# Rotary embedding of a grouped attention: the swap of neighbouring features by a VectorE shuffle instead of a TensorE permutation product

## The chip, the cores and the metric

The kernel runs on one core of a Trainium2 chip. The metric is the device time of one launch in microseconds (us), as a median of runs.

## The reference, cut to what matters

A small vision transformer: a patch embedding, a decay attention, a grouped-query attention with rotary embedding, a mixture of 16 experts, a ternary attention, and a mixture of 8 experts. It takes 16 images of 37 tokens with 192 features, in float32. The change touches the rotary embedding of the second attention alone (12 query heads and 3 key heads of 64 features):

```python
def apply_rope(t, cos, sin):
    B, S, H, _ = t.shape
    tr = t.reshape(B, S, H, HD // 2, 2)
    c = cos[None, :, None, :]
    s = sin[None, :, None, :]
    r0 = tr[..., 0] * c - tr[..., 1] * s
    r1 = tr[..., 0] * s + tr[..., 1] * c
    return jnp.stack([r0, r1], axis=-1).reshape(B, S, H, HD)
```

So each feature is multiplied by a cosine, and its neighbour (0 with 1, 2 with 3, ...) by a signed sine, and the two are added.

## The kernel before, in words

The 592 tokens are laid out as 6 tiles of 111 rows (three images each), in two groups of three tiles, so a group has 333 columns where features lie on the partitions. The order of work is written out by hand: each engine has one program (`block.tensor`, `block.vector`, `block.scalar`, `block.gpsimd`), its instructions run in the order in which they are written, and semaphores link the engines.

In the second attention a group g goes through four units u. A unit is a pair of blocks (b = 0, 1) of 128 features: two heads each. The steps of a unit, n = 4g + u being its number:

- TensorE projects (`project_qk2`, its products are in `packed_pairs`, L385 and L389) into a PSUM slot (`slot`).
- ScalarE copies the slot to `raw[:, n % 2]` in SBUF (L1162), 128x666. It waits until the unit two before has been swapped and multiplied by the cosine, since the buffer is theirs.
- TensorE multiplies `raw` by a 128x128 permutation matrix (`swap_qk2`, L511), which exchanges the partitions 0 and 1, 2 and 3, and so on. This goes into another PSUM slot. It is written after the next unit's projection; the last one of a group stands behind the value projection (`project_rows`, L369).
- GpSimd multiplies `raw` by the cosine into `rcos`, in two operations (L1049), after the rotation two before.
- VectorE (`rotated`) multiplies the swapped slot by the sine into `rsin`, in two operations (L1494), and adds `rsin` and `rcos` into `qk2` (L1501).

`raw`, `rsin` and `rcos` are parts of `area_d`, and `qk2` of `area_c`; the profile names them so. The cosine and sine tables are in `consts_sb`.

PSUM slots come from a ring of four (`take`): before a slot is used again TensorE waits for a semaphore that its last user's reader sets.

Around this, VectorE's order is: the statistics of group 1 of the first attention's output (last L1377, L1380), rotations (0,0) and (0,1), the normalised rows `xn` of group 1 (L1389, which TensorE turns at L357 and L359 before it can project group 1, and ScalarE copies to `x_t` at L1152), rotations (0,2) and (0,3), the rows `y` of group 1 (also L1389), rotations (1,0) to (1,3), and then the row maxima of the scores (L1521). The scores of tile 0 (L542 masks, L538) need the rotations of group 0 alone. ScalarE's exponentials (L1176) wait for the maxima; TensorE runs products without use (`keep_warm`, L475) behind the first tile's scores, and starts the second tile's scores when the first exponentials are there.

## Time and profile before

| what | value |
|---|---|
| median of 3 runs | 419.64 us (418.88 to 423.8) |
| the profiled execution's own time | 421.55 us |
| its span, first to last instruction | 419.7 us |
| mean granted TensorE clock | 0.986 |

The profile is of one execution. Times in it count from the start of its span. PE is TensorE's products, PEld its weight loads, DVE VectorE, ACT ScalarE, POOL GpSimd. An f32 product is recorded as several pieces (x4 for two products), and ends of products are modelled.

### The profile page before, as it was taken

How to read it: one execution, taken by the hardware profiler on the slowest of the kernel's cores; microseconds unless marked ns; L12 is line 12 of the kernel's file. 1: busy time of each engine (PE TensorE's matmuls, PEld its weight loads, DVE VectorE, ACT ScalarE, POOL GpSimd, SP SyncE). 2: the span in 40 equal slices, each digit the busy share in tenths (PEclk: the TensorE clock that was granted, in tenths of full speed). 3: DMA queues.
4: the chain of work that ended last, by engine and by line, in shares of the span. 5: the costliest groups of instructions: out<-in, count | busy, mean ns of one | idle time of the engine just before them, and what ended most of it. 6: DMA issues, size and time to landing. Idle time of an engine off the chain costs nothing.

```text
span 419.7 us, 7181 instructions
## 1 busy us (share of the span) xinstructions
PE 372.8 (89%) x2745; PEld 262.1 (62%) x2745; DVE 229.2 (55%) x658; ACT 133.1 (32%) x364; POOL 93.5 (22%) x104
## 2 busy tenths in 40 slices
PE   0397988899999999999699989999988899999996
PEld 0396555746545667785399879984546766566653
DVE  3816702685935455337333522221997797984764
ACT  0215423002223799212043222310227745211310
POOL 0401400012641443200326565520000001000000
PEclk9999999999999999999989999999999799999999
DMA  8970000005300000018539894206400000000000
GB/s 224 363 174 2 0 2 0 3 0 180 159 2 2 2 1 2 0 34 281 214 99 278 285 293 167 59 30 172 202 2 0 3 1 2 2 0 2 25 0 19
DMA packets 16471, 34.46 MB, mean 82 GB/s; under 512 B 3358, under 2 KB 8910, under 8 KB 16308
## 3 DMA queue, kind: packets, MB, share of 16 engines
q1 hardware_dynamic: 14554, 29.60, 21.9%
q0 software_dynamic: 1824, 4.36, 3.5%
q8 instruction: 23, 0.38, 0.4%
q14 instruction: 12, 0.10, 0.1%
q10 hardware_dynamic: 58, 0.03, 0.0%
HBM read 30.97 MB, written 3.13 MB: 81 GB/s over the span
## 4 chain that ended last, share of the span: by engine, by line
PE 64%; DVE 19%; DMA 7%; issue 5%; ACT 3%; POOL 2%; SPq 0%; DVEq 0%; POOLq 0%; ACTq 0%
PE slot L385 8%; PE slot L726 5%; PE slot L674 5%; PE slot L389 5%; PE slot L369 4%; PE slot L740 4%; DMA area_c<-xs_dram,area_d 4%; PE slot L413 3%; PE slot L732 3%; PE slot L538 3%; PE slot L610 3%; PE slot L511 3%; DVE stats L1366 2%; PE slot L575 2%; PE slot L359 2%
## 5 line engine op out<-in xcount | busy, mean ns | idle before, releaser
L1003 POOL TENSOR_TENSOR rstd<-var_eps,half_neg 111x3 f32<-111x3 f32 x20 | 17.3, 868 | 187.7 <-DVE var_eps L1380 110.9
L475 PE MATMUL slot<-ident_bf 128*128 128x512 bf16 x236 | 54.2, 380 | 1.5 <-DVE area_c L1712 1.0
L1703 DVE TENSOR_TENSOR area_c<-area_c,slot 128x384 f32<-128x384 f32 x19 | 10.5, 555 | 52.1 <-ACT area_c L1243 42.8
L475 PEld LDWEIGHTS slot<-ident_bf 128*128 128x128 bf16 x236 | 21.9, 98 | 26.7 <-issue 1.6
L1089 POOL DMA_INDIRECT ys_dram<-area_c,area_d x19 | 21.7, 1143 | 33.9 <-DVE area_c L1712 33.9
L1521 DVE TENSOR_REDUCE nmax<-slot 111x6 f32<-111x666 f32 (+2 forms) x24 | 20.3, 848 | 11.5 <-PE slot L538 8.2
L1176 ACT ACTIVATE area_e<-slot,nmax 111x111 f32<-111x111 f32 x72 | 24.2, 376 | 6.2 <-DVE nmax L1521 6.2
L1074 POOL DMA_INDIRECT area_c<-xs_dram,area_d x19 | 18.6, 979 | 21.2 <-DVE area_d L1637 15.7
L674 PE MATMUL slot<-area_b,area_w 128*111 128x192 f32 (+1 forms) x108 | 23.0, 342 | 0.1
L1231 ACT ACTIVATE area_c<-slot,norm_cols_sb 128x128 f32<-128x128 f32 x38 | 11.9, 363 | 32.3 <-PE slot L715 32.1
L385 PE MATMUL slot<-x_t,area_a 128*128 128x333 f32 (+1 forms) x72 | 21.8, 426 | 0.0
L1258 ACT ACTIVATE area_w<-slot 128x333 f32<-128x333 f32 (+1 forms) x18 | 7.5, 418 | 42.5 <-PE slot L389 42.5
L1059 POOL TENSOR_TENSOR area_e<-area_e,rsum 111x888 f32<-111x888 f32 (+1 forms) x12 | 15.3, 1298 | 24.7 <-DVE rsum L1536 24.7
L674 PEld LDWEIGHTS slot<-area_b,area_w 128*111 128x111 f32 (+1 forms) x108 | 14.9, 165 | 7.9 <-issue 6.3
L413 PE MATMUL slot<-area_e,area_b 128*111 128x192 f32 x72 | 14.3, 365 | 6.3 <-DVE area_b L1408 3.9
L1741 DVE SCALAR_TENSOR_TENSOR h<-slot,rt,h 111x192 f32<-111x192 f32 (+1 forms) x48 | 17.0, 410 | 5.0 <-PE slot L674 5.0
L1243 ACT ACTIVATE area_c<-slot 128x384 f32<-128x384 f32 x19 | 9.3, 490 | 31.6 <-PE slot L732 31.6
L1448 DVE TENSOR_TENSOR area_e<-slot,area_w 111x666 f32<-111x666 f32 x12 | 9.5, 843 | 17.9 <-PE slot L448 17.9
L413 PEld LDWEIGHTS slot<-area_e,area_b 128*111 128x111 f32 x72 | 13.6, 202 | 6.9 <-issue 6.8
L404 PE MATMUL slot<-consts_sb,area_a 111*128 111x111 f32 x36 | 5.4, 325 | 14.0 <-DVE area_a L1389 14.0
L1176 ACT ACTIVATION_READ_ACCUMULATOR area_e<-slot,nmax 111x1 f32 x72 | 16.6, 230 | 0.0
L740 PE MATMUL slot<-area_w,area_c 128*128 128x192 f32 x78 | 16.2, 343 | 0.1
(259 smaller groups left out, 768.8 us busy)
## 6 DMA issues: line engine op xcount, KB each, us to landing
area_e<-w_gate_up SPq DMA_DIRECT2D x10, 576.0 KB, 5.0
area_a<-w_gate_up SPq DMA_DIRECT2D x9, 576.0 KB, 4.4
area_w<-w_down SPq DMA_DIRECT2D x13, 288.0 KB, 5.7
area_a<-patches SPq DMA_DIRECT2D x6, 336.0 KB, 5.4
area_e<-w_down SPq DMA_DIRECT2D x6, 288.0 KB, 8.1
area_a<-w SPq DMA_DIRECT2D x1, 1728.0 KB, 8.8
area_c<-ys_dram SPq DMA_DIRECT2D x4, 252.0 KB, 5.1
w_tern_sb<-w_tern SPq DMA_DIRECT2D x1, 864.0 KB, 11.8
```

Source lines behind the costliest of these rows:

```text
L385: mm(outs[b], w[:, b, :], columns[:, 0, :], start=True, stop=False, skip_group_check=True)
L389: last = mm(outs[b], w[half, 2, :], columns[half, 1, :], start=False, stop=True, skip_group_check=True)
L413: last = mm(by_tile(slot)[:, i, :], patch_t[:, c, tile_cols(t)], wp_sb[:, c, :], start=(c == 0), stop=(c == PCH - 1))
L475: mm(bank, ident_bf[:], ident_bf[:].unsqueeze(1).to_broadcast([128, 4, 128]), start=True, stop=True)
L674: last = mm(by_tile(slot, rows=rows)[:, i, :], hid[:, k % 2, i * ROWS:i * ROWS + rows], w2_sb[:, order[n], :], start=True, stop=True)
L726: mm(slot[:, gate_or_up, m * BLOCK:(m + 1) * BLOCK], w[:, at:at + 128], xb_t[:, n % 2, 0, :], start=(m == 0), stop=False, skip_group_check ...
L740: last = mm(slot[:, 0, 0:E], hid_t[:, n % 2, c, :], expert_down(blocks[n])[:, c, :], start=(c == 0), stop=(c == 2))
L1003: nc.gpsimd.tensor_tensor(rstd[:, norm, gt(g)], ve[:, norm, gt(g)], half_neg[:, gt(g)], ALU.pow).then_inc(S["norm_rstd"], 1)
L1074: nc.gpsimd.indirect_dma_start(xb[:, n % XB, :], None, xs_dram, bass.IndirectOffsetOnAxis(ap=source_u[:, blocks[n]:blocks[n] + 1], axis=0) ...
L1089: nc.gpsimd.indirect_dma_start(ys_dram, bass.IndirectOffsetOnAxis(ap=dest_u[:, blocks[n]:blocks[n] + 1], axis=0), yb[:, n % YB, :], None). ...
L1176: last = fn(p_buf[:, (TILES + n) % PB, at, :], src(i), ACT.Exp, bias=nmax[:, n, at:at + 1], accum_out=rsum[:, n, at:at + 1])
L1521: return v.tensor_reduce(dst, src, AX.X, ALU.max, negate=True)
```

## The change

TensorE no longer makes the swap products, and no PSUM slots are taken for them. VectorE begins each rotation with a `stream_shuffle`, which permutes the partitions within each block of 32 (here p to p ^ 1) and copies `raw` to `rsin`; the two multiplications by the sine then work on `rsin` in place. `qk2_swapped` is now set by the shuffle, so ScalarE's copy into `raw` waits for VectorE where it waited for TensorE.

```diff
@@ -503,14 +503,6 @@
-            def swap_qk2(g, u):
-                n = 4 * g + u
-                pe.wait_ge(S["qk2_raw"], n + 1)
-                slot = take(pe, ("swap", g, u), ("qk2_sin", n + 1))
-                for b in range(2):
-                    last = mm(slot[:, b, 0:COLS], const("swap"), raw[:, n % 2, b, :], start=True, stop=True)
-                last.then_inc(S["qk2_swapped"], 1)
-
@@ -519,10 +511,7 @@
                 for u in range(4):
                     project_qk2(g, u)
-                    if u:
-                        swap_qk2(g, u - 1)
                 project_rows(x_t, wv2_sb, g, ("v2", g), "v2_done", ("v2_copied", g + 1))
-                swap_qk2(g, 3)
@@ -1489,11 +1478,12 @@
             def rotated(g, u):
                 n = 4 * g + u
+                dve.wait_ge(S["qk2_raw"], n + 1)
+                v.stream_shuffle(rsin[:, n % 2], raw[:, n % 2], [p ^ 1 for p in range(32)]).then_inc(S["qk2_swapped"], 1)
                 dve.wait_ge(S["qk2_swapped"], n + 1)
                 for b in range(2):
-                    last = v.tensor_tensor(rsin[:, n % 2, b, :].rearrange("p (i s) -> p i s", s=SEQ),
-                                           slot_of[("swap", g, u)][:, b, 0:COLS].rearrange("p (i s) -> p i s", s=SEQ),
-                                           sin[:, u // 3, :].unsqueeze(1).to_broadcast([128, COLS // SEQ, SEQ]),
+                    swapped = rsin[:, n % 2, b, :].rearrange("p (i s) -> p i s", s=SEQ)
+                    last = v.tensor_tensor(swapped, swapped, sin[:, u // 3, :].unsqueeze(1).to_broadcast([128, COLS // SEQ, SEQ]),
                                            ALU.mult)
                 last.then_inc(S["qk2_sin"], 1)
```

On TensorE, before, group 0 from the second unit's projection to the value projection (L385 and L389 project, L511 swaps):

```order
L385 MATMUL slot<-x_t,wqk_sb 128x333 [waits o1_gated]
L385 MATMUL slot<-x_t,wqk_sb 128x333
L389 MATMUL slot<-x_t,wqk_sb 128x333 x2
L511 MATMUL slot<-area_d,consts_sb 128x333 [waits x_t_ready,qk2_raw]
L511 MATMUL slot<-area_d,consts_sb 128x333
L385 MATMUL slot<-x_t,wqk_sb 128x333 [waits attn1_normed]
L385 MATMUL slot<-x_t,wqk_sb 128x333
L389 MATMUL slot<-x_t,wqk_sb 128x333 x2
```

And after, the last two projections of group 0, the values, and the turning of group 1's rows:

```order
L385 MATMUL slot<-x_t,wqk_sb 128x333 [waits x_t_ready]
L385 MATMUL slot<-x_t,wqk_sb 128x333
L389 MATMUL slot<-x_t,wqk_sb 128x333 x2
L385 MATMUL slot<-x_t,wqk_sb 128x333 [waits attn1_normed]
L385 MATMUL slot<-x_t,wqk_sb 128x333
L389 MATMUL slot<-x_t,wqk_sb 128x333 x2
L369 MATMUL slot<-wv_sb,x_t 111x192 [waits qk2_raw]
L369 MATMUL slot<-wv_sb,x_t 111x192 x5
L357 MATMUL slot<-consts_sb,xn 128x111 [waits qk2_raw,x_normed]
```

The projections now follow each other directly, and the turning of group 1's rows (which waits for `x_normed`) follows the value projection.

On VectorE, before, from the end of group 1's statistics to the rows `xn`:

```order
L1380 TENSOR_SCALAR var_eps<-mean_var 111x3
L1494 TENSOR_TENSOR area_d<-slot,consts_sb 128x333 [waits qk2_swapped]
L1494 TENSOR_TENSOR area_d<-slot,consts_sb 128x333
L1501 TENSOR_TENSOR area_c<-area_d 128x2x333 [waits qk2_cos,qk2_sin]
L1494 TENSOR_TENSOR area_d<-slot,consts_sb 128x333 [waits qk2_swapped]
L1494 TENSOR_TENSOR area_d<-slot,consts_sb 128x333
L1501 TENSOR_TENSOR area_c<-area_d 128x2x333 [waits qk2_cos,qk2_sin]
L1389 TENSOR_SCALAR xn<-h,mean_var,rstd 111x192 [waits norm_rstd]
```

The same place after (line numbers are lower by 11, and from the shuffle on by 8 to 10):

```order
L1369 TENSOR_SCALAR var_eps<-mean_var 111x3
L1482 STREAM_SHUFFLE area_d<-area_d 128x666 [waits qk2_raw]
L1486 TENSOR_TENSOR area_d<-area_d,consts_sb 128x333 [waits qk2_swapped]
L1486 TENSOR_TENSOR area_d<-area_d,consts_sb 128x333
L1491 TENSOR_TENSOR area_c<-area_d 128x2x333 [waits qk2_cos,qk2_sin]
L1482 STREAM_SHUFFLE area_d<-area_d 128x666 [waits qk2_raw]
L1486 TENSOR_TENSOR area_d<-area_d,consts_sb 128x333 [waits qk2_swapped]
L1486 TENSOR_TENSOR area_d<-area_d,consts_sb 128x333
L1491 TENSOR_TENSOR area_c<-area_d 128x2x333 [waits qk2_cos,qk2_sin]
L1378 TENSOR_SCALAR xn<-h,mean_var,rstd 111x192 [waits norm_rstd]
```

Each rotation has one instruction more, the multiplications read `area_d` (SBUF) where they read `slot` (PSUM), and two more instructions stand before the rows `xn`.

## Rows read from the trace of the kernel before

**Rows 1.** The page: busy times, and the chain's shares by engine

```profile
PE 372.8 (89%) x2745; PEld 262.1 (62%) x2745; DVE 229.2 (55%) x658; ACT 133.1 (32%) x364; POOL 93.5 (22%) x104
...
PE 64%; DVE 19%; DMA 7%; issue 5%; ACT 3%; POOL 2%; SPq 0%; DVEq 0%; POOLq 0%; ACTq 0%
```

**Rows 2.** The chain that ended last, 97 to 145 us, shares by line

```profile
by line: PE slot L511 22.0%; PE slot L385 20.0%; PE slot L389 12.7%; PE slot L369 11.9%; PE slot L538 10.3%; PE slot L475 9.0%; PE slot L542 4.0%; PE slot L575 3.2%; PE slot L359 2.2%; PE slot L482 1.7%; PE slot L357 1.2%; ACT x_t L1152 1.2
```

**Rows 3.** TensorE's timeline, 97 to 120 us: start, us, engine, line, operation

```profile
102.77 1.28 PE L385 MATMUL slot<-x_t,wqk_sb 128*128 128x333 f32 x4
...
105.97 1.28 PE L385 MATMUL slot<-x_t,wqk_sb 128*128 128x333 f32 x4
...
109.17 3.02 PE L369 MATMUL slot<-wv_sb,x_t 128*111 128x192 f32 x12
112.12 1.39 PE L511 MATMUL slot<-area_d,consts_sb 128*128 128x333 f32 x4
113.35 0.26 PE L357 MATMUL slot<-consts_sb,xn 111*128 111x111 f32 x1
...
116.19 1.39 PE L385 MATMUL slot<-x_t,wqk_sb 128*128 128x333 f32 x4 [1.07 <-ACT x_t L1152]
...
118.26 1.39 PE L385 MATMUL slot<-x_t,wqk_sb 128*128 128x333 f32 x4
```

**Rows 4.** VectorE's timeline, 104 to 136 us

```profile
104.77 0.16 DVE L1380 TENSOR_SCALAR var_eps<-mean_var 111x3 f32<-111x3 f32 x1
104.83 0.91 DVE L1494 TENSOR_TENSOR area_d<-slot,consts_sb 128x333 f32<-128x333 f32 x2
105.78 1.55 DVE L1501 TENSOR_TENSOR area_c<-area_d 128x666 f32<-128x666 f32 x1
...
108.95 2.49 DVE L1389 TENSOR_SCALAR xn<-h,mean_var,rstd 111x192 f32<-111x192 f32 x3
111.37 0.90 DVE L1494 TENSOR_TENSOR area_d<-slot,consts_sb 128x333 f32<-128x333 f32 x2
...
115.27 0.95 DVE L1389 TENSOR_SCALAR y<-h,mean_var,rstd 111x192 f32<-111x192 f32 x3
121.77 0.92 DVE L1494 TENSOR_TENSOR area_d<-slot,consts_sb 128x333 f32<-128x333 f32 x2 [5.55 <-PE slot L511]
...
133.30 0.85 DVE L1501 TENSOR_TENSOR area_c<-area_d 128x666 f32<-128x666 f32 x1
134.07 1.07 DVE L1521 TENSOR_REDUCE nmax<-slot 111x8 f32<-111x888 f32 x1
```

**Rows 5.** TensorE's timeline, 132 to 144 us: the first tiles' scores

```profile
132.15 0.54 PE L542 MATMUL slot<-causal_bf,ident_bf 111*111 111x444 bf16 x2
...
138.11 0.56 PE L542 MATMUL slot<-causal_bf,ident_bf 111*111 111x444 bf16 x2
...
143.76 0.54 PE L542 MATMUL slot<-causal_bf,ident_bf 111*111 111x444 bf16 x2
```

**Rows 6.** Line L1389 alone: ns of one, least, median and most

```profile
L1389 DVE TENSOR_SCALAR area_a<-area_a,mean_var,rstd x6: 661/762/941, 12.0 to 18.8; 111x768 f32<-111x768 f32 x6
```

**Rows 7.** GpSimd's timeline, 100 to 121 us: products with the cosine

```profile
105.76 2.27 POOL L1049 TENSOR_TENSOR area_d<-area_d,consts_sb 128x333 f32<-128x333 f32 x2
...
108.80 3.34 POOL L1049 TENSOR_TENSOR area_d<-area_d,consts_sb 128x333 f32<-128x333 f32 x4
119.19 1.60 POOL L1049 TENSOR_TENSOR area_d<-area_d,consts_sb 128x333 f32<-128x333 f32 x2 [7.04 <-ACT area_d L1162]
```

**Rows 8.** Windows: us, busy of each engine, granted clock, DMA, GB/s

```profile
205.89:209.00 3.11, 0.44 (x3) 0.21 (x3) 0.00 (x0) 0.62 (x2) 2.40 (x3) 1.00 0.36 104
...
210.00:211.00 1.00, 1.00 (x7) 0.98 (x6) 0.00 (x0) 0.98 (x2) 0.71 (x1) 0.55 0.42 131
211.00:213.00 2.00, 2.00 (x15) 1.57 (x14) 0.00 (x0) 0.49 (x2) 0.00 (x0) 0.50 0.26 66
213.00:214.00 1.00, 1.00 (x8) 1.00 (x8) 0.50 (x1) 0.88 (x3) 0.00 (x0) 0.74 0.00 0
```

## The prediction

> **What bounds the kernel now.** I read the page's shares first, then the chain that ended last, then the timelines of the stage that the change touches. TensorE is busy 89% of the span against VectorE's 55%, and 64% of the chain is on TensorE [rows 1]. That is an average over many stages, so the stage itself has to be read. Between 97 and 145 us the chain runs on TensorE almost alone, and the swap product, L511, is the largest line of it with 22.0% [rows 2]. TensorE's timeline shows it without gaps: a projection without a swap behind it takes 2.07 us (116.19 to 118.26), a projection with a swap 3.20 us (102.77 to 105.97), and the swap behind the value projection 1.23 us (112.12 to 113.35) [rows 3]. VectorE is not idle by much in the first group: it finishes the norm statistics of group 1 at 104.93 (104.77 and 0.16), rotates, normalises (108.95) and rotates again; in the second group it waits 5.55 us for L511 at 121.77 and less before each of the others [rows 4]. The stage ends for both engines at once: the first scores on TensorE begin at 132.15, the last rotation ends at 134.15, and the row maximum (L1521) that releases the exponentials follows at once and ends at 135.14 [rows 4, 5]. So the number to find is the end of that maximum after the change.
>
> **What the change removes.** Eight swap products on TensorE. Per group three of them cost 1.13 us of its time (3.20 - 2.07) and the fourth 1.23 us, so 4.6 us a group and 9.2 us in all [rows 3]. The PSUM slots that they took go too, which makes no wait: the later users of the ring are freed by ScalarE's copies, which come early.
>
> **What it adds.** VectorE gets eight shuffles of 128x666 f32. No row shows one. Bounds: the fastest VectorE operation of such a size from SBUF to SBUF is L1389 with 768 elements in 0.66 us, so about 0.58 us for 666; two passes at the rate of L1501 (0.85 us for 666 elements) would be 1.7 us [rows 4, 6]. I take 0.86 us, by the row that it is nearest to, L1501, with the same elements, partitions and memory. The Trainium skill, "VectorE: DVE Perf Modes", in the section on the perf-mode tiers, says that a shuffle has only the one-element-per-cycle program, at about 2400 ns for 2048 elements where the f32 product of two tensors takes 2293; by that it would be some 0.1 us dearer here, 0.8 us over eight.
>
> The two multiplications by the sine now read the shuffled copy in SBUF and not PSUM. Alone that is no dearer: two take 0.92 us from PSUM [rows 4], and the 666-element sum with both inputs in SBUF has the same rate. One rotation on VectorE then is 0.86 + 0.92 + 0.85 and about 0.09 of hand-over (0.04 shows between L1494 and L1501) = 2.72 us, against 1.80 before. ScalarE's copy into raw now also waits for the shuffle two units earlier; that is early enough as long as VectorE is at most two units behind.
>
> **VectorE's queue by hand.** From 104.93: eight rotations 21.8, two normalisations of three rows 1.9 (0.95 at 115.27), the maximum 1.05 [rows 4]. Never idle and never blocked, it would end at 129.7, that is 5.4 us before today's 135.14. Does it idle? After xn is written, TensorE turns it, ScalarE copies, TensorE projects, ScalarE copies raw, and GpSimd starts on it: 5.84 us in the profile (113.35 to 119.19) [rows 3, 7]. VectorE has two rotations and a normalisation there, 6.4 us, so it does not wait.
>
> **The blocking.** GpSimd multiplies raw by the cosine in two operations of 0.82 us per unit. Where they meet VectorE, VectorE loses: L1501 at 105.78 took 1.55 us where 0.85 is usual, beside the GpSimd pair of 105.76, which itself took 2.27 instead of 1.60; and the three rows of L1389 at 108.95 took 2.49 instead of 0.95, one per GpSimd operation [rows 4, 7]. L1494, with one input in PSUM, ran its 0.90 us at 111.37 beside GpSimd's operations unhindered [rows 4, 7]. So the change moves sixteen multiplications from the kind that passes to the kind that (like L1501) has both inputs in SBUF. The Trainium skill states the rule in "SBUF — State Buffer", in the section on the two separate sides: one port pair is shared by VectorE and GpSimd, is held for a whole instruction, and is wanted by a VectorE operation with two SBUF inputs; the two rows agree, and a shuffle with its single input would pass by it. Without that rule the sum would be the one of rival 1 below, with it the one that follows here.
>
> A cosine pair starts when its raw copy is there and the rotation two before is finished, so with VectorE behind it falls beside the shuffle and multiplications of the next rotation. One blocking costs at most 0.70 us (1.55 - 0.85); I take 0.6, as GpSimd's operation has mostly begun. Placed by hand: units 0 and 1 meet pairs 1 and 2, three blockings (1.8); xn meets pair 3, 1.2 us (of the 1.54 that it loses today); units 2 and 3 meet none, since pair 4 must wait for the new group; units 4, 5 and 6 meet pairs 4 to 7, five blockings (2.9); unit 7 none. Sum 5.9. Maximum at 129.7 + 5.9 = 135.6, against 135.14: **+0.5 us**. TensorE's 9.2 us are not on the path any more.
>
> **What TensorE does meanwhile.** In group 0 the value projection (2.95 us, from 109.17 to 112.12 in the profile) ends three swaps of 1.13 us earlier, at 108.7 [rows 3]. Then TensorE waits for xn, which VectorE writes at 114.3 instead of 111.4: 104.93, two rotations of 2.72, 1.8 of blocking, and 0.95 and 1.2 for the three rows. That is 5.6 us idle. In group 1 it projects from about 118 (114.3, then 2.84 for turning and copying as from 113.35 to 116.19, and some 0.9 for the clock, below), four times 2.07, then 2.95 for the values and 6.0 for the first tile's scores with its thirteen warming products (132.15 to 138.11 today) [rows 3, 5]: until 135.2. Then it waits for the first exponentials, near 138.5 (0.4 later than today): 3.3 us idle. In the profile a gap of this kind has a price: in the 3.11 us to 209.00 TensorE was busy 0.44 us, and a microsecond later it ran at the lower of its two levels, 1.2 GHz, for some 3.4 us (granted clock 0.55, 0.50 and 0.74 in the stretches from 210 to 214: 0.9, 2.0 and 0.5 us of the low level) [rows 8]. Such a stretch costs up to half its length, 1.7 us, where TensorE is the bound. After the first gap it is not (VectorE is; only the turning of xn is slower, by 0.9 us, which VectorE's two rotations just cover). After the second it is: from 138.1 TensorE works through the attention tiles with no gap, 5.65 us a tile (138.11 to 143.76) [rows 5]. So **+1.7 us**.
>
> **Sum.** +0.5 + 1.7 = +2.2 us. The profiled execution took 421.55 us (span 419.7), so it would take 423.8. That execution lies 1.9 us above the median of the three shown, 419.64; the forecast of a median is 419.64 + 2.2 = **421.8 us**.
>
> **Rivals.**
> 1. *Multiplications pass GpSimd.* Only the sums and xn are blocked, as today: 3.0 of the 5.9 us go, the maximum ends at 132.7, 2.4 us early. The second gap of TensorE is then under 1.5 us; one of 1.07 us ahead of 116.19 passed without a low clock [rows 3], so none is counted. 419.64 - 2.4 = 417.2. For it: a first blocking may hit GpSimd instead. Against: L1501's row.
> 2. *The shuffle is blocked as well.* It reads and writes SBUF as L1389 does, which was blocked with a single input [rows 4]. About four more blockings of 0.5 us: maximum at 137.6, with the clock 419.64 + 2.4 + 1.7 = 423.7.
> 3. *The shuffle is dear.* At the upper bound of 1.7 us, eight add 6.7 us to VectorE's queue, which is the path: 428.5. Nothing in the profile speaks for it except that nothing shows a shuffle.
> 4. *Nothing is blocked, or TensorE stays the bound.* If VectorE kept up altogether, 9.2 us would go: 410.4. Against it stands VectorE's queue: even unblocked it ends only 5.4 us early, which is 414.2.
>
> Rival 1 is the one on the other side of no change. It decides at one place, sixteen multiplications beside GpSimd, and where they lose less than about 2.4 us together the maximum ends before today's 135.14, and the stage is faster.
>
> **How the numbers follow.** Forecast 0.45, rival 1 0.22, rival 2 0.18, rival 3 0.07, rival 4 0.08. The likeliest gives 421.8. Its own range is 419.5 to 425, without a low stretch below and with one about twice as long above; taking in rivals 1 and 2 gives 416.8 to 426, with dear shuffles and a full gain left out. Two per cent, about what a measurement of this kernel can tell from no change, is 8.4 us: only the whole gain of rival 4 (0.02) or the dearest shuffle (0.04) gets there, so 0.94 stays within.
>
> **What would show it.** Right: shuffles of 0.8 to 1.0 us; the multiplications at 0.5 us for some and over 1 us for others, beside GpSimd's pairs; VectorE without idle time from 105 to 135; TensorE idle over 4 us ahead of the turning of group 1's rows; the maximum ending within 1 us of 135.6; a stretch of granted clock 0.5 at the start of the tiles. Wrong: all multiplications near 0.5 us (rival 1); shuffles stretched beside GpSimd (rival 2); VectorE waiting for raw; or TensorE at full clock throughout, which leaves only the +0.5.

## The result, and the profile after

The kernel got slower. On the same chip the median was 433.71 us against 423.02 us before, and the ratio is 1.030 (95% interval 1.0253 to 1.0348). In what follows a time is the median of all executions, while a ratio is that of the means without the slow executions, those more than 1.5% above the fastest of their kernel, so the two need not agree. The forecast was 421.8 us with a range up to 426.0, from a median before of 419.64, so the change cost about 10.7 us by the medians where 2.2 were expected. The profiled execution after took 434.02 us (span 432.2), the one before 421.55 (span 419.7): 12.5 us of span to account for.

The page of the kernel after, busy times and the chain's shares:

```profile
PE 374.8 (87%) x2713; PEld 261.3 (60%) x2713; DVE 239.6 (55%) x674; ACT 132.9 (31%) x364; POOL 94.7 (22%) x104
...
PE 59%; DVE 23%; issue 6%; DMA 5%; ACT 4%; POOL 2%; SPq 0%; DVEq 0%; POOLq 0%; ACTq 0%
```

Against [rows 1], TensorE has 32 recorded products fewer and yet is busy 2.0 us longer, 374.8 for 372.8: some of its work was slowed. VectorE's share of the chain went from 19% to 23%.

VectorE's timeline after, in the stage of the change:

```profile
104.57 0.92 DVE L1482 STREAM_SHUFFLE area_d<-area_d 128x666 f32<-128x666 f32 x1
105.52 2.24 DVE L1486 TENSOR_TENSOR area_d<-area_d,consts_sb 128x333 f32<-128x333 f32 x2
107.80 0.85 DVE L1491 TENSOR_TENSOR area_c<-area_d 128x666 f32<-128x666 f32 x1
...
109.52 1.56 DVE L1486 TENSOR_TENSOR area_d<-area_d,consts_sb 128x333 f32<-128x333 f32 x2
...
111.88 1.99 DVE L1378 TENSOR_SCALAR xn<-h,mean_var,rstd 111x192 f32<-111x192 f32 x3
...
113.80 0.90 DVE L1482 STREAM_SHUFFLE area_d<-area_d 128x666 f32<-128x666 f32 x1
114.73 0.92 DVE L1486 TENSOR_TENSOR area_d<-area_d,consts_sb 128x333 f32<-128x333 f32 x2
...
122.71 0.01 DVE L1482 LOAD_MASK_SELECT area_d<-area_d  x1 [2.62 <-ACT area_d L1151]
...
123.65 1.48 DVE L1486 TENSOR_TENSOR area_d<-area_d,consts_sb 128x333 f32<-128x333 f32 x2
...
126.94 1.51 DVE L1486 TENSOR_TENSOR area_d<-area_d,consts_sb 128x333 f32<-128x333 f32 x2
128.48 1.35 DVE L1491 TENSOR_TENSOR area_c<-area_d 128x666 f32<-128x666 f32 x1
...
130.71 2.02 DVE L1486 TENSOR_TENSOR area_d<-area_d,consts_sb 128x333 f32<-128x333 f32 x2
...
136.20 1.60 DVE L1511 TENSOR_REDUCE nmax<-slot 111x8 f32<-111x888 f32 x2
```

GpSimd's timeline after, the first and the last cosine pairs of the stage:

```profile
105.48 1.92 POOL L1038 TENSOR_TENSOR area_d<-area_d,consts_sb 128x333 f32<-128x333 f32 x2
...
128.10 4.27 POOL L1038 TENSOR_TENSOR area_d<-area_d,consts_sb 128x333 f32<-128x333 f32 x4 [0.43 <-ACT area_d L1151]
```

All eight shuffles take 0.90 to 0.92 us. The pairs of multiplications are 0.92 us free of GpSimd and 1.48 to 2.24 beside it (the one at 105.52 beside GpSimd's of 105.48, the one at 130.71 beside those of 128.10 to 132.37). And VectorE waits 2.62 us for the raw copy of unit (1,0), which the prediction had ruled out. The first row maximum, 1.07 us of the last row, ends at about 137.27. From the first rotation to that end this is 32.70 us, against 30.31 before (104.83 to 135.14) [rows 4].

TensorE's timeline after:

```profile
105.42 3.11 PE L369 MATMUL slot<-wv_sb,x_t 128*111 128x192 f32 x12
113.92 0.45 PE L357 MATMUL slot<-consts_sb,xn 111*128 111x111 f32 x1 [5.39 <-DVE xn L1378]
...
117.90 2.59 PE L385 MATMUL slot<-x_t,wqk_sb 128*128 128x333 f32 x4 [1.07 <-ACT x_t L1141]
...
121.82 2.59 PE L385 MATMUL slot<-x_t,wqk_sb 128*128 128x333 f32 x4
...
127.18 1.39 PE L385 MATMUL slot<-x_t,wqk_sb 128*128 128x333 f32 x4
...
140.24 0.56 PE L531 MATMUL slot<-causal_bf,ident_bf 111*111 111x444 bf16 x2 [1.91 <-ACT area_e L1165]
...
173.53 6.10 PE L599 MATMUL slot<-wout_sb,area_b 128*111 128x192 f32 x36
...
287.76 1.24 PE L729 MATMUL slot<-area_w,area_c 128*128 128x192 f32 x6
293.11 19.61 PE L475 MATMUL slot<-ident_bf 128*128 128x512 bf16 x78 [4.11 <-issue]
312.56 0.46 PE L763 MATMUL slot<-ident_bf,xn 111*96 111x111 bf16 x6
```

The two idle times that were expected are there (5.39 us ahead of the turning, 1.91 ahead of the second tile's scores), and behind each the same instructions run slower: a projection's first part takes 2.59 us where it took 1.39. The windows of the kernel after, with the columns of [rows 8], give the granted clock:

```profile
111.00:113.00 2.00, 0.00 (x0) 0.00 (x0) 1.97 (x5) 0.00 (x0) 0.90 (x2) 0.50 0.00 0
113.00:125.00 12.00, 10.01 (x31) 4.58 (x31) 9.20 (x19) 1.69 (x3) 2.35 (x3) 0.53 0.00 1
125.00:137.00 12.00, 12.00 (x65) 6.45 (x64) 11.76 (x18) 4.23 (x7) 5.91 (x6) 1.00 0.01 3
...
142.00:152.00 10.00, 10.00 (x45) 6.68 (x45) 2.98 (x5) 4.66 (x25) 3.52 (x4) 0.52 0.00 0
152.00:160.00 8.00, 8.00 (x66) 5.70 (x64) 4.07 (x6) 6.22 (x33) 2.55 (x2) 1.00 0.01 2
291.00:299.00 8.00, 5.89 (x16) 2.19 (x17) 0.40 (x2) 0.00 (x0) 0.00 (x0) 0.57 0.62 180
```

TensorE stands at 1.2 GHz three times. The trace's records of the clock, which are finer than these windows, give 110.68 to 124.33 us (13.65 us), 141.40 to 151.64 (10.24 us) and 291.59 to 298.42. The first begins 2.2 us into TensorE's idle time and goes on for 10.4 us after the turning has begun; the second begins 1.2 us after TensorE has work again, and it is busy all through it. For the later part, the rows of the kernel before that answer to those of after are these, TensorE's timeline:

```profile
166.70 6.10 PE L610 MATMUL slot<-wout_sb,area_b 128*111 128x192 f32 x36
...
281.29 1.24 PE L740 MATMUL slot<-area_w,area_c 128*128 128x192 f32 x6
283.51 17.01 PE L475 MATMUL slot<-ident_bf 128*128 128x512 bf16 x78 [0.98 <-DVE area_c L1712]
300.81 0.50 PE L774 MATMUL slot<-ident_bf,xn 111*96 111x111 bf16 x6 [0.29 <-DVE xn L1769]
```

With these the 12.5 us can be laid out by stretch:

| stretch | before, us | after, us | change |
|---|---|---|---|
| start to the first rotation on VectorE | 104.83 | 104.57 | -0.26 |
| first rotation to the end of the first row maximum | 30.31 | 32.70 | +2.39 |
| from there to the second tile's scores on TensorE | 2.97 | 2.97 | 0 |
| second tile's scores to the output projection | 28.59 | 33.29 | +4.70 |
| output projection to the experts' last product | 114.59 | 114.23 | -0.36 |
| that product to the first product on the next stage's `xn` | 19.52 | 24.80 | +5.28 |
| from there to the end | 118.89 | 119.64 | +0.75 |

Three losses, then: in VectorE's queue, in the attention tiles at the low clock, and 150 us later at a place which the diff does not touch. There TensorE's program has a branch over a body that isn't run with this data (`with pe.If(late)`), and behind it 78 warming products (L475) bridge the time until VectorE has `xn`. These start after a wait of 4.11 us where it was 0.98, and take 19.61 us where they took 17.01, since the third low stretch reaches into them.

### The profile page after: what moved, and what is told of

Read it like the earlier page. It is cut to its first block, busy times and chain, and to the rows that moved or that the text cites. A ratio compares the mean times of both kernels' runs of the same rounds, so it can differ in the third digit from the quotient of the medians.

```text
span 432.2 us, 7125 instructions
## 1 busy us (share of the span) xinstructions
PE 374.8 (87%) x2713; PEld 261.3 (60%) x2713; DVE 239.6 (55%) x674; ACT 132.9 (31%) x364; POOL 94.7 (22%) x104
## 4 chain that ended last, share of the span: by engine, by line
PE 59%; DVE 23%; issue 6%; DMA 5%; ACT 4%; POOL 2%; SPq 0%; DVEq 0%; POOLq 0%; ACTq 0%
PE slot L385 6%; PE slot L475 5%; PE slot L715 5%; PE slot L663 5%; PE slot L729 4%; PE slot L389 3%; DMA area_c<-xs_dram,area_d 3%; PE slot L413 3%; PE slot L721 3%; PE slot L527 3%; PE slot L599 3%; PE slot L369 3%; PE slot L564 2%; DVE stats L1355 2%; PE slot L359 2%
## 5 line engine op out<-in xcount | busy, mean ns | idle before, releaser
L475 PE MATMUL slot<-ident_bf 128*128 128x512 bf16 x236 | 58.1, 399 | 4.6 <-issue 4.1
L475 PEld LDWEIGHTS slot<-ident_bf 128*128 128x128 bf16 x236 | 23.0, 102 | 32.3 <-issue 9.3
L385 PE MATMUL slot<-x_t,area_a 128*128 128x333 f32 (+1 forms) x72 | 21.8, 426 | 0.0
L1038 POOL TENSOR_TENSOR area_d<-area_d,consts_sb 128x333 f32<-128x333 f32 x16 | 14.6, 936 | 13.1 <-ACT area_d L1151 11.4
```

What stands on the lines that cost most here:

```text
L385: mm(outs[b], w[:, b, :], columns[:, 0, :], start=True, stop=False, skip_group_check=True)
L475: mm(bank, ident_bf[:], ident_bf[:].unsqueeze(1).to_broadcast([128, 4, 128]), start=True, stop=True)
```

## The experiments

The theory after the result had three parts: (A) the blockings and the wait of 2.62 us lengthen VectorE's queue; (B) TensorE's two idle times bring the low clock, which makes the wait of 2.62 and the slow tiles; (C) something in TensorE's instruction stream makes the branch dear. The rival for B was that the slower clock is there by chance. For C the first guess was that it is a matter of where the branch lands.

Against chance speaks, ahead of any test of B, how well it repeats. Twelve executions of the kernel after have a mean granted clock of 0.933 to 0.957, and all 70 of the kernel before that stood beside the experiments have 0.966 to 0.996. Two variants below that run the same instructions up to the branch (the one with a longer never-run body, and the one with 48 for 78 products) have both stretches again, 13.65 and 10.24 us long.

### Warming the two gaps

The kernel after, with 24 warming products ahead of the turning of group 1's rows:

```diff
             for g in range(GROUPS):
+                if g:
+                    keep_warm(24)
                 pe.wait_ge(S["x_normed"], 2 + g + 1)
```

> The changed kernel with 24 warming products (5.1 us) before TensorE waits for xn of group 1. Theory (clock): the low stretch of 111 to 125 us is gone, VectorE does not wait 2.6 us for raw(1,0), and the first row maximum ends 2.4 us earlier (near 135); the second gap grows and keeps its low stretch and its 4.7 us. Rival (the low clock in group 1 is covered by VectorE's queue, as the prediction had it): the maximum ends less than 0.7 us earlier. What happens behind the branch is open, as 48 instructions are added before it; it is read apart.

Measured: 432.69 us, ratio 1.0237 (1.0147 to 1.0327). Its windows:

```profile
108.00:117.00 9.00, 7.81 (x42) 3.67 (x43) 8.86 (x16) 2.35 (x6) 3.97 (x5) 1.00 0.04 16
117.00:121.00 4.00, 4.00 (x10) 1.79 (x10) 2.95 (x7) 0.62 (x1) 0.00 (x0) 0.57 0.01 2
121.00:140.00 19.00, 16.02 (x93) 8.32 (x91) 15.11 (x24) 8.46 (x32) 8.74 (x9) 1.00 0.01 2
142.00:152.00 10.00, 10.00 (x82) 6.64 (x82) 5.22 (x10) 8.92 (x50) 4.42 (x4) 1.00 0.01 2
```

The low stretch shrank from 13.65 to 3.41 us, VectorE's wait from 2.62 to 1.13, and the first maximum starts at 134.67 instead of 136.20. The tiles ran at full clock even though TensorE waited 2.98 us ahead of the second tile, longer than the 1.91 us that were followed by a low stretch in the kernel after. So one idle time by its length does not decide, and the expectation, which had the second low stretch stay, missed there. The median hardly gained all the same. In the profiled execution, one of the two shorter of four (430.19 us, mean clock 0.967), another low stretch of 10.24 us stands at 189 to 199 us, in the experts; the two longer ones (434.9 and 435.78 us) have a mean clock of 0.956, and where they lost it isn't known.

The kernel after, with more warming products in the second gap alone:

```diff
                 if t == 0:
-                    keep_warm(12, psum[2][:, 0])
+                    keep_warm(21, psum[2][:, 0])
```

> The changed kernel with 9 more warming products behind the first tile's scores (21 for 12). Theory (clock): the low stretch of 142 to 152 us is gone or moves, and the time from the second tile's scores to the output projection falls from 33.3 us to about 28.6, as before the change (4.7 us less). The low stretch in group 1 and the late maximum stay. Rival (the attention tiles are slow for another reason, say VectorE or GpSimd behind): 33 us stay.

Measured: 427.74 us, ratio 1.0082 (1.0042 to 1.0123). The first low stretch stayed (13.65 us), the second is gone, and the tiles take what they took before:

```profile
141.87 0.56 PE L531 MATMUL slot<-causal_bf,ident_bf 111*111 111x444 bf16 x2
...
170.46 6.10 PE L599 MATMUL slot<-wout_sb,area_b 128*111 128x192 f32 x36
```

That is 28.59 us, for 33.29 in the kernel after and 28.59 before. The whole 4.70 us of the tiles is the clock's, and nine warming products take it away. The median falls by more than that. In the trace the stretch from the output projection to the experts' last product is shorter too, 111.55 us (170.46 to 282.01) for 114.23, with no low stretch where the kernel after has one of 3.41 us.

Both gaps warmed, with five more products while `x_t` is copied:

```diff
+                if g:
+                    keep_warm(24)
                 pe.wait_ge(S["x_normed"], 2 + g + 1)
...
+                if g:
+                    keep_warm(5)
                 pe.wait_ge(S["x_t_ready"], 2 + g + 1)
...
-                    keep_warm(12, psum[2][:, 0])
+                    keep_warm(26, psum[2][:, 0])
```

> The changed kernel with TensorE busy in all its waits of the stage: 24 warming products before xn of group 1, 5 while x_t is copied, 26 for 12 behind the first tile's scores. Clock theory: no low stretch between 105 and 160 us, first row maximum ends within 0.7 us of 135.1, output projection starts within 1 us of the 166.7 of the kernel before. Code theory, second form: what counts is how many instructions TensorE has executed ahead of the branch (the products kept unread, 64 more than in the changed kernel, had a gap of 1 us; 18, 48 and an unexecuted 64 more had one of 3.8 to 3.9); here 86 more stand ahead, so the gap is about 1 us. Together: ratio 0.995 to 1.008. Rival (the unread products helped because the late stage keeps another clock, not by position): a gap over 3 us and a ratio over 1.012.

Measured: 419.93 us, ratio 0.995 (0.9894 to 1.0006). Its windows and, from TensorE's timeline, the second tile and what stands behind the branch:

```profile
108.00:117.00 9.00, 8.88 (x48) 4.09 (x47) 8.86 (x16) 2.35 (x6) 3.73 (x5) 1.00 0.04 14
...
140.00:166.00 26.00, 26.00 (x209) 17.61 (x208) 13.66 (x23) 23.36 (x126) 10.38 (x9) 1.00 0.01 2
```

```profile
137.18 0.56 PE L535 MATMUL slot<-causal_bf,ident_bf 111*111 111x444 bf16 x2 [0.26 <-ACT area_e L1169]
...
282.70 17.01 PE L475 MATMUL slot<-ident_bf 128*128 128x512 bf16 x78 [0.88 <-DVE area_c L1706]
```

With no low clock VectorE does not wait in the stage, and its queue alone makes the maximum start at 133.14, some 0.9 us before the 134.07 of the kernel before [rows 4]. Of this, 0.58 us is that the first rotation starts at 104.25 and not at 104.83; from there to the end of the first row maximum it is 29.96 us, against 30.31 before and 32.70 after. All three losses are gone at once, the third too (a wait of 0.88). That was expected as well, by an account of C which the tests further down had suggested: what counts is how many instructions TensorE executes ahead of the branch.

### The blocking by itself

The kernel after, where ScalarE writes a plain copy into `rcos` and GpSimd makes no cosine product. It leaves out the multiplication by the cosine.

```diff
-                    for b in range(2):
-                        last = nc.gpsimd.tensor_tensor(
...
-                    last.then_inc(S["qk2_cos"], 1)
...
+                    fn(rcos[:, n % 2], slot_of[("qk2", g, u)][:, :, 0:COLS], ACT.Copy).then_inc(S["qk2_cos"], 1)
```

> The changed kernel without the cosine product in the second attention: ScalarE copies each slot a second time in its place, GpSimd does nothing there. This leaves out the multiplication by the cosine. Blocking theory: every pair of sine multiplications takes 0.92 us and every sum 0.85, where they took up to 2.24 and 1.35, so VectorE saves 4.5 to 5 us between 104.5 and 136 us, less what it then waits for TensorE; the maximum ends 2.5 to 5 us earlier. Rival (multiplications in place in SBUF are dear by themselves): some pairs stay over 1.4 us.

Measured: 423.5 us, ratio 1.0049 (0.9991 to 1.0107). VectorE's timeline, for the places that were stretched:

```profile
105.28 0.95 DVE L1477 TENSOR_TENSOR area_d<-area_d,consts_sb 128x333 f32<-128x333 f32 x2
...
109.71 0.95 DVE L1369 TENSOR_SCALAR xn<-h,mean_var,rstd 111x192 f32<-111x192 f32 x3
...
119.47 0.01 DVE L1473 LOAD_MASK_SELECT area_d<-area_d  x1 [2.58 <-ACT area_d L1139]
...
130.75 1.07 DVE L1502 TENSOR_REDUCE nmax<-slot 111x8 f32<-111x888 f32 x1
```

Every multiplication, sum and normalisation is back at its free duration (0.92 to 0.95, 0.85 and 0.95 us): the stretching is GpSimd's. The maximum starts 5.45 us earlier, as against 5.75 us of blockings in the kernel after; VectorE still waits 2.58 us behind a low clock, and 0.52 us more one unit later. Its shuffles are as long as in the kernel after, so they had not been blocked.

### What makes the branch dear

First try, on where the branch lands: 32 products put into the body that is never run.

```diff
             with pe.If(late):
+                keep_warm(32, psum[0][:, 0, :])
                 run_blocks("late")
```

> The changed kernel, with 32 products (64 instructions) added to TensorE's program in the body of the branch that is never taken in this data, so nothing more is executed. They put back the number of instructions that the change took out ahead of the branch's end. Theory (code position): TensorE's 4.1 us without work behind the branch (289 to 293 us) comes from a block of instructions that has to be fetched after the jump, and depends on where the jump lands; with the old position the gap is about 1 us again, the low stretch behind it is gone, and the kernel takes about 5.7 us less than the changed one: 428, ratio to before 1.013 to 1.02. Rival: the gap has another cause (late work of another engine, the low clocks before), and the time stays at 433 to 434, ratio 1.03.

Measured: 434.13 us, ratio 1.0278 (1.0189 to 1.0366), wait 3.92 us. Moving the landing place by 64 instructions changed nothing, and C in this form fell.

Next, eight products like the swaps, without use, put back in their places:

```diff
                     project_qk2(g, u)
+                    if u:
+                        unread_product(g, u - 1)
                 project_rows(x_t, wv2_sb, g, ("v2", g), "v2_done", ("v2_copied", g + 1))
+                unread_product(g, 3)
```

> The changed kernel, but TensorE also makes eight products of the removed kind at their old places, on x_t, and nobody reads them. TensorE's code has its old length and it has work in both gaps. Theory (clock): no low stretch in 105 to 160 us, VectorE does not wait for raw(1,0), the first row maximum ends about 2.4 us earlier than in the changed kernel (within 0.7 us of the kernel before), the 4.7 us in the attention tiles and the 5.7 us behind the branch are gone; ratio to before 0.995 to 1.010. Rival (VectorE's longer queue is the loss, the clock only goes with it): the maximum stays 2 us late or more and the ratio is over 1.012.

Measured: 425.28 us, ratio 1.0018 (0.9964 to 1.0072). The wait behind the branch is 0.99 us, the tiles take 28.57 us, and one low stretch of 3.41 us is left (119.5 to 122.9). The earlier maximum that was expected did not come: it starts at 138.50, or 136.2 with the 2.3 us taken off by which this execution was late from its start, no earlier than in the kernel after. VectorE waits 1.66 us there for the first scores: with its swap-like work kept and the turning as late as VectorE makes it, TensorE is the late one again. The low stretch has its part in this: the projection that starts at 119.34 takes 3.73 us and not 2.07.

The same number of instructions with almost no work in them, 32 products of 8 columns in the first gap:

```diff
+                if g:
+                    n = ring["uses"] % RING
+                    for s, value in ring["freed"][n]:
+                        pe.wait_ge(S[s], value)
+                    for _ in range(32):
+                        mm(psum[n][:, 0, 0:8], ident_bf[:], ident_bf[:, 0:8], start=True, stop=True)
                 pe.wait_ge(S["x_normed"], 2 + g + 1)
```

> The changed kernel with 32 products of 8 columns (64 instructions) in TensorE's wait for xn of group 1. They restore the number of executed instructions ahead of the branch and hardly warm anything. Code theory: the gap behind the branch is about 1 us instead of 4.1, the first product behind the warming ones comes at its proper time, and about 5.7 us of the loss go: ratio 1.012 to 1.018, with the low stretches in 110 to 152 us still there. Rival (the gap follows from the low clocks ahead): gap of 4 us, ratio 1.025 to 1.03.

Measured: 430.51 us, ratio 1.0217 (1.0157 to 1.0278). Both low stretches stay as long as in the kernel after (13.65 and 10.24 us), but TensorE's timeline at the branch is that of the kernel before:

```profile
292.49 1.24 PE L735 MATMUL slot<-area_w,area_c 128*128 128x192 f32 x6
294.72 17.01 PE L475 MATMUL slot<-ident_bf 128*128 128x512 bf16 x78 [0.99 <-DVE area_c L1708]
```

From the last expert product to the product on `xn` it takes 19.88 us, near the 19.52 of the kernel before. This parts B from C: the third loss is not made by the first two. The ratio came out above the 1.012 to 1.018 expected, though. Sorted by the number of TensorE instructions that each trace records ahead of the branch (semaphore instructions among them), the thirteen kernels profiled up to the last test fall into two groups:

| kernel | instructions ahead | wait ahead of the 78 products, us |
|---|---|---|
| after; never-run body longer; no cosine; 48 for 78 | 3753 | 4.11; 3.92; 3.86; 4.09 |
| second gap warmed | 3771 | 3.83 |
| first gap warmed | 3801 | 3.83 |
| before, 16 fewer | 3809 | 0.97 |
| products kept | 3816 | 0.99 |
| short products | 3817 | 0.99 |
| two shuffled, 20 warming products | 3823 | 0.88 |
| before | 3825 | 0.98 |
| two shuffled, tuned | 3825 | 0.88 |
| both gaps warmed | 3839 | 0.88 |

The line lies between 3801 and 3809; what holds below 3753 and above 3839 isn't shown. The wait is the branch's own: the trace's record of TensorE's compare-and-branch instruction is 3.33 to 3.62 us long in the first six and 0.38 to 0.50 in the others. To turn the kernel before into a dear one without touching its second attention, some of the 28 warming products ahead of the slot search were replaced by fewer and longer ones. The first attempt, 16 of them by 4 f32 products, was short of the line:

```diff
-            keep_warm(28)
+            keep_warm(12)
+            bank = psum[ring["uses"] % RING][:, 0, :]
+            for _ in range(4):
+                mm(bank, ident, ident.unsqueeze(1).to_broadcast([128, 4, 128]), start=True, stop=True)
```

> The kernel before, with 16 of 28 warming products ahead of the experts replaced by 4 f32 products of about the same time together, which makes 16 instructions fewer ahead of the branch and changes nothing else. Position theory: the gap behind the branch grows from 1 us to about 4 us, the products on xn come 4 to 6 us later, and the ratio to before is 1.008 to 1.015. Rival (the gap belongs to the changed rotations): no gap, ratio 0.997 to 1.003.

Measured: 421.42 us, ratio 0.9971 (0.9936 to 1.0006), wait 0.97 us: the expectation missed. The other kernels leave the line open between 3801 and 3816, and 3809 lies in this gap, so the run narrowed it and tested nothing else. The second attempt leaves 2 of the 28 and puts 6 f32 products, 28 instructions fewer than before:

> The kernel before, with 26 of the 28 bf16 warming products ahead of the slot search (between the two experts' rankings) replaced by 6 f32 products of the same size, which take about the same time (5.4 us for 5.5) in 28 instructions fewer. It differs from the run with 16 fewer by 12 instructions. Theory of the instruction count (kernels whose trace shows 3801 TensorE instructions or fewer ahead of the branch behind the experts wait some 4 us behind it, those with 3809 or more some 1 us): the count falls from 3825 to 3797, so the first warming product behind the branch waits 3.8 to 4.2 us (issue) and the ratio to the kernel before is 1.008 to 1.015. Rival, the count only happens to go along with something else that the change and its variants do in the second attention, which is untouched here: the wait stays 0.9 to 1.0 us and the ratio is 0.997 to 1.003.

Measured: 426.34 us against 423.22, and TensorE's timeline is

```profile
280.00 1.24 PE L743 MATMUL slot<-area_w,area_c 128*128 128x192 f32 x6
285.58 19.86 PE L475 MATMUL slot<-ident_bf 128*128 128x512 bf16 x78 [4.34 <-issue]
305.27 0.46 PE L777 MATMUL slot<-ident_bf,xn 111*96 111x111 bf16 x6
```

The trace records 3797 instructions ahead of the branch, the wait is 4.34 us and the branch instruction itself 3.84, in a kernel whose second attention is that of before. From the last expert product to the product on `xn` it takes 25.27 us for 19.52. So the rival fell and the count holds. The expected ratio was missed, though: the comparison gives 1.0025 (0.9966 to 1.0083), and the medians, 0.7% apart, stand just under the expected 0.8%. One of its twelve runs took 419.04 us, near the fastest of the kernel before (418.32), and the ratio hangs on it. Spans at the same mean clock say more. Six of the twelve are some 4 us longer than those of the kernel before: 423.0 and 423.0 us against 419.3 and 419.3 at 0.986 to 0.988, and 424.8 to 425.3 against 420.6 to 421.5 in seven of eight at 0.979. Two are longer by less than 2 us (at 0.984 and 0.967), three have no counterpart at their clock, and the fastest, at 0.996, has 417.2 against 416.5 and 417.0, as if it had not waited. Only one execution was profiled, so this isn't shown, and what the branch costs on average is less certain than what it cost in the traces.

What is fetched tells the mechanism. A queue named "instruction" (q8) moves a program in pieces of 16 KB. That it is TensorE's is read from its rhythm: in the kernel before, between 83 and 277 us, one piece starts for every 201 to 285 instructions that TensorE is recorded to execute. Its row in the DMA view of the kernel before, for 275 to 283 us, and then of the kernel with 16 fewer, for 275 to 282 us, both ahead of the landing:

```profile
q8 instruction: 1, 0.02, 0.7%
```

```profile
q8 instruction: 1, 0.02, 1.0%
```

The kernel after has no such row from 275 to 289 us, and the one with 28 fewer none from 265 to 281 us; they have two each behind the last expert product, here the kernel after in 289 to 297 us:

```profile
q8 instruction: 2, 0.03, 1.8%
```

All fourteen traces divide in this way. In the seven with the short wait a piece starts 5.1 to 6.1 us ahead of the branch instruction; in the seven with the long one none does in the 14 us before it, and the next starts 0.9 to 1.1 us after it has begun. So where the count ahead of the branch is high enough, one piece more has been fetched while the experts were at work, and the jump lands in what is there; where it isn't, TensorE waits for the piece first. That the landing place lies in just this piece is inferred from the times. The Trainium skill has this rule in "Runtime: NRT & Kernel Launch", in the section on instruction fetch mechanics: a taken branch to a place outside of what has been fetched has to wait for the fetch. The traces agree, with waits of 3.8 to 4.3 us for 0.9 to 1.0.

What the wait sets off is the rest of the third loss. The kernel after with 48 for 78 warming products:

```diff
-            keep_warm(78)
+            keep_warm(48)
```

> The changed kernel with 48 instead of 78 warming products behind the branch. Theory: the gap behind the branch costs nothing by itself; TensorE is late because it still has to work off a fixed number of warming products, which in the kernel before ended just ahead of VectorE's rows xn. With 30 fewer (6.4 us) TensorE is free before xn is written, so from the end of the experts to the first product on xn it takes about 19.5 us instead of 24.8, though the gap of 4 us stays: ratio 1.015 to 1.019. Rival (what follows the gap is late for DMA or VectorE): 24 us stay, ratio 1.03.

Measured: 430.5 us, ratio 1.0214 (1.014 to 1.0287), a little more than was expected. The wait stays at 4.09 us, but from the last expert product (289.67) to the product on `xn` (308.18, now held up 0.20 us by VectorE) it takes 18.51 us for 24.80. The 78 products fit the time until VectorE has `xn` in the kernel before (VectorE holds up the product on `xn` by 0.29 us there); started late and at the low clock they overrun it.

### Two shuffles only

The kernel before, where the units (1,0) and (1,1) alone are shuffled, 20 for 12 warming products behind the first tile's scores. VectorE waits for TensorE at these two [rows 4], so it has time to spare.

```diff
+        SHUFFLED = (4, 5)
...
+                if n in SHUFFLED:
+                    dve.wait_ge(S["qk2_raw"], n + 1)
+                    v.stream_shuffle(rsin[:, n % 2], raw[:, n % 2], [p ^ 1 for p in range(32)]).then_inc(S[by], 1)
```

> The kernel before with only two of the eight rotations changed, units (1,0) and (1,1), where VectorE waited 5.55 and 1.4 us for TensorE's swap; eight more warming products behind the first tile's scores keep TensorE at work and its instruction count at the branch. If VectorE's free time is what makes a shuffle cheap: TensorE ends the stage 2.2 us earlier, the maximum ends 1.5 to 2.2 us earlier, ratio to before 0.993 to 0.997. Rival (no shuffle pays, as blocking by GpSimd or ScalarE's longer wait eats it): ratio 0.999 or more.

Measured: 420.34 us, ratio 0.9981 (0.9924 to 1.0037). The maximum starts at 132.08, 2.0 us before the 134.07 of the kernel before, but the scores of the second tile start at 137.71, held back by the 20 warming products, and the ratio is a little above the 0.993 to 0.997 expected. The same with 5 warming products while `x_t` is copied, 13 behind the scores, and 31 for 28 ahead of the slot search:

> The kernel before with two rotations by shuffle, units (1,0) and (1,1), and the warming products fitted: 13 behind the first tile's scores, 5 while x_t of group 1 is copied, 31 for 28 ahead of the experts (two instructions more ahead of the branch than before). In the run with 20 the maximum ended at 133.15, but the second tile's scores waited for warming products until 137.71. Theory: maximum again near 133.1, second tile's scores at 136.2 instead of 138.1, output projection near 164.8 instead of 166.7, ratio 0.993 to 0.997. Rival: something else holds the tiles (GpSimd's scaling, VectorE), and the ratio is 0.998 or more.

Measured: 421.73 us against 423.34, ratio 0.9959 (0.992 to 0.9998). In the profile the scores of the second tile start at 136.44 and the output projection at 165.01, 1.7 us before the 166.70 of the kernel before. It and the kernel with both gaps warmed have the lowest ratios here, 0.4 and 0.5% under the kernel before, and the second's interval includes no change.

## Why the prediction was wrong

**Held: TensorE's products and who is bound.** The 9.2 us of swaps did leave TensorE's path and brought next to nothing (0.35 us with both gaps warmed); VectorE's queue became the bound of the stage, and TensorE waited 5.39 us (predicted 5.6) for `xn`.

**Held: the prices on VectorE.** A shuffle is 0.90 to 0.92 us (taken as 0.86), a free rotation 113.80 to 116.47, 2.67 us (taken as 2.72). The Trainium skill, "VectorE: DVE Perf Modes", in the section on the perf-mode tiers, has about 2400 ns for a shuffle and 2293 for an f32 product of 2048 elements each. Scaled to 666 elements, an estimate from these is 0.03 to 0.04 us more than a sum, not the 0.1 us that the prediction made of them. The trace agrees that the shuffle is a little dearer, with 0.91 beside 0.85.

**Held: the blocking.** Units 0 and 1 lost 1.32 and 0.64 us (predicted 1.8 together), `xn` 1.04 (1.2), units 4 to 6 0.56, 0.59, 0.50 and 1.10 (2.9, though five blockings of 0.6 would be 3.0): 5.75 us for 5.9, each where it was placed. Without GpSimd's products the maximum started 5.45 us earlier. Rival 1 fell by this, rival 2 by shuffles that were never stretched, rival 3 by their 0.91 us, rival 4 by the maximum. The port rule of the Trainium skill, "SBUF — State Buffer", in the sections on the two separate sides and on who interferes with whom, takes in instructions with two inputs in SBUF and the two-port modes that the normalisation's kind of instruction can run in, and leaves out one with a single input outside of these modes. The traces agree on all three kinds: multiplications and sums are stretched (up to 2.24 and 1.35 us), and so is the f32 normalisation (1.99 us for three rows), while the shuffle isn't.

**Failed: "only the turning of xn is slower, by 0.9 us, which VectorE's two rotations just cover".** The low stretch was taken as 3.4 us from the one example in the profile [rows 8]; it lasted 13.65 us and reached over the turning, a whole projection and the first part of the next. Turning and copy took 3.98 us (113.92 to 117.90) for 2.84, and the projection 3.92 (117.90 to 121.82) for 2.07: 3.0 us more where 0.9 stood. VectorE had 6.3 us of other work for a path of 8.9 us, and waited 2.62. Without that wait its 32.70 us are 30.08, less than the 30.31 of before; with both gaps warmed they were 29.96. So "+0.5 us" became +2.39, and the whole of it is the clock. That VectorE waits for raw is one of the signs which the prediction had named for being wrong.

**Failed in size: the second low stretch, "up to half its length, 1.7 us".** The place and the half were right. The length was 10.24 us and the cost 4.70. The range allowed for a stretch about twice as long, not three and four times. The idle time ahead of it was 1.91 us and not the 3.3 predicted, since the first low stretch had TensorE begin the first tile's scores at 132.30 and not near 129.3.

**Missing: the branch.** No step spoke of anything behind the attention. That 72 instructions fewer (64 of products with their weight loads, 8 of semaphores) move where a jump lands relative to what has been fetched, and that a string of 78 products then no longer fits its time, cost 5.28 us in the trace. The profile of before shows both, the instruction queue on the page and the 78 products in one row of the timeline, and neither was read with the question what depends on the number of instructions.

**The sum.** Predicted +2.2; in the traces +2.39, +4.70 and +5.28, with small items of -0.26, -0.36 and +0.75, make 12.5. The direction was right through the clock alone: the queue's own share, forecast as +0.5, is -0.35 us where the clock stays high, and most of the forecast, 1.7 of 2.2, was the clock's too. The size was some five times too small. The 4% given to slower by over 2% stood on the dearest shuffle alone, which had nothing to do with what happened.

**Open.** What exactly decides how long a low stretch lasts: TensorE waited 2.98 us in one kernel without one behind it, and 1.91 and 1.95 us in two others (the kernel after, and the one without cosine products) with 10.24 us of it. The runs show only that filling the idle time with large products removes it or leaves 3.41 us of it, and that 32 small ones, 0.95 us of work, leave it as it was. Open too is how often the branch waits in executions that weren't profiled.

## What to carry to other kernels

Taking work from the busiest engine makes idle time there, and on TensorE idle time can cost nearly as much as the work did (here 2.62 and 4.70 us through the low clock, the branch left aside, for 9.2 us of products): price each new gap by the longest low stretch that could follow it, not by one example, and ask what else runs in that time. A rotation that moves to VectorE with both inputs in SBUF pays for GpSimd's work beside it, so count the instructions that meet and not only the operations that are added. And if a program has a taken branch or a fixed string of filler products further on, look there again after a change in the number of instructions ahead of it.

## What the hardware showed that was not expected

- A granted clock of 1.2 GHz held for 13.65 us and for 10.24 us while TensorE was busy for 10.01 of 12 and for 10.00 of 10 us. The one example that the prediction had taken from the profile of before was 3.4 us.
- A branch on TensorE whose wait is 0.9 to 1.0 us with 3809 or more recorded instructions ahead of it and 3.8 to 4.3 us with 3801 or fewer, in fourteen kernels with 3753 to 3839 of them, whatever work they did.
- A shuffle of 128x666 f32 takes 0.90 to 0.92 us with or without GpSimd at work, with 0.01 us for loading its mask.
